# One stage list for all engines, or one list for each

### Which function is being tuned?

```python
def _L0_xattn_ref(...):          # 8 heads of 64, context of 64 keys
    sim = einsum('bihd,bjhd->bhij', q, k) * scale
    out = softmax(where(mask, sim, max_neg)) @ v @ W_o + b_o
def _L0_ffn_ref(...):            # 16 experts of 64, the best 4 by sigmoid
    scores_all = relu(einsum('btd,edh->bteh', x, keys))
    values_all = einsum('bteh,ehv->btev', scores_all, values)
    out = sum of the 4 selected, weighted
def _L1_xattn_ref(...):
    topv, topi = top_k(scores, 32);  probs = softmax(topv)
    # the result scales and shifts (FiLM) the input and output of
    # s4d(): a long convolution by rfft with a kernel K made of
    #   K = 2 * einsum('dn,dnl->dl', dC, exp(dtA * arange(L))).real
    # then layernorm, gelu(x @ W1) @ W2, residual
def _L1_ffn_ref(...):            # 8 experts, each takes a fixed number of tokens
    layernorm, gelu(x @ fc1) @ fc2, weighted
```

### What does the change do?

The one list gives way to four, one for TensorE, VectorE, ScalarE and GpSimd. Each holds stages that its engine had before, in another order. No stage's own instructions are altered. The lists are cut here to the first entries and to those that the prediction speaks of.

```diff
-SCHEDULE = [
-    (KERN, 0, "steps", 0), (KERN, 0, "steps", 1), (ATTEND, 0, "keys", 0), (KERN, 0, "centre", 0), (KERN, 0, "centre", 1),
...
-    (KERN, 0, "powers", 1), (ATTEND, 0, "attend", 4), (ATTEND, 0, "soften", 4), (KERN, 0, "phases", 3), (ATTEND, 0, "attend_out"),
-    (ATTEND, 0, "route"), (ATTEND, 0, "turn_route"), (ATTEND, 0, "attend_sum"), (MID, 0, "mlp", 0), (MID, 0, "mlp", 1),
-    (ATTEND, 0, "gates", 0), (ATTEND, 0, "gates", 1), (KERN, 0, "powers", 2), (ATTEND, 0, "gates", 2), (ATTEND, 0, "gates", 3),
-    (KERN, 0, "centre", 4), (ATTEND, 0, "spread"), (KERN, 0, "phases", 4), (KERN, 0, "centre", 5), (KERN, 0, "film_row"),
...
-]
+TENSOR_ORDER = [
+    (ATTEND, 0, "keys", 0), (KERN, 0, "centre", 0), (KERN, 0, "centre", 1), (KERN, 0, "centre", 2), (KERN, 0, "powers", 0),
...
+    (ATTEND, 0, "attend_out"), (ATTEND, 0, "route"), (ATTEND, 0, "turn_route"), (KERN, 0, "powers", 2), (KERN, 0, "centre", 4),
+    (MID, 0, "mlp", 0), (ATTEND, 0, "spread"), (MID, 0, "mlp", 1), (KERN, 0, "centre", 5), (KERN, 0, "powers", 3), (MID, 0, "text", 0),
...
+]
+VECTOR_ORDER = [
...
+    (ATTEND, 0, "soften", 1), (ATTEND, 0, "soften", 2), (ATTEND, 0, "soften", 3), (KERN, 0, "powers", 1), (KERN, 0, "bias"),
+    (ATTEND, 0, "soften", 4), (KERN, 0, "phases", 3), (ATTEND, 0, "attend_sum"), (KERN, 0, "powers", 2), (ATTEND, 0, "gates", 0),
+    (ATTEND, 0, "gates", 1), (ATTEND, 0, "gates", 2), (ATTEND, 0, "gates", 3), (KERN, 0, "phases", 4), (KERN, 0, "film_row"),
...
+]
+SCALAR_ORDER = [
...
+]
+GPSIMD_ORDER = [
...
+]
 def take(stages, order):
     for _, b, name, *t in order:
-        if name in stages:
-            stages[name](b, *t)
+        stages[name](b, *t)
...
-        def trips(eng, stages):
-            take(stages, SCHEDULE)
+        def trips(eng, stages, order):
+            take(stages, order)
```

More of the change, by code:

```diff
@@ new lines @@
+SCALAR_ORDER = [
+    (KERN, 0, "steps", 0), (KERN, 0, "steps", 1), (KERN, 0, "centre", 0), (KERN, 0, "centre", 1), (KERN, 0, "means"),
+    (KERN, 0, "phases", 0), (KERN, 0, "centre", 2), (KERN, 0, "powers", 0), (ATTEND, 0, "keys", 0), (KERN, 0, "phases", 1),
+    (KERN, 0, "centre", 3), (ATTEND, 0, "keys", 1), (KERN, 0, "phases", 2), (ATTEND, 0, "attend", 0), (ATTEND, 0, "keys", 2),
+    (ATTEND, 0, "attend", 1), (ATTEND, 0, "attend", 2), (ATTEND, 0, "attend", 3), (KERN, 0, "powers", 1), (ATTEND, 0, "attend", 4),
+    (KERN, 0, "phases", 3), (KERN, 0, "powers", 2), (ATTEND, 0, "gates", 0), (ATTEND, 0, "attend_out"), (ATTEND, 0, "turn_route"),
+    (KERN, 0, "bias"), (ATTEND, 0, "gates", 1), (KERN, 0, "centre", 4), (ATTEND, 0, "spread"), (KERN, 0, "phases", 4),
+    (KERN, 0, "powers", 3), (ATTEND, 0, "gates", 2), (KERN, 0, "centre", 5), (MID, 0, "text", 0), (KERN, 0, "phases", 5),
+    (KERN, 0, "powers", 4), (KERN, 0, "phases", 6), (KERN, 0, "powers", 5), (ATTEND, 1, "keys", 0), (ATTEND, 1, "keys", 1),
+    (MID, 0, "text", 1), (KERN, 0, "phases", 7), (ATTEND, 1, "attend", 0), (ATTEND, 0, "gates", 3), (ATTEND, 1, "keys", 2),
+    (KERN, 0, "powers", 6), (ATTEND, 1, "attend", 1), (ATTEND, 1, "attend", 2), (KERN, 0, "powers", 7), (KERN, 0, "kernel", 0),
+    (MID, 0, "rows", 0), (ATTEND, 1, "attend", 3), (MID, 0, "text", 2), (KERN, 0, "kernel", 1), (ATTEND, 1, "attend", 4),
+    (MID, 0, "weigh"), (KERN, 0, "kernel", 2), (KERN, 0, "kernel", 3), (KERN, 0, "kernel", 4), (KERN, 0, "kernel", 5),
+    (ATTEND, 1, "attend_out"), (ATTEND, 1, "gates", 0), (MID, 0, "rows", 1), (LAST, 0, "film", 0), (ATTEND, 1, "turn_route"),
+    (ATTEND, 1, "gates", 1), (ATTEND, 1, "spread"), (ATTEND, 1, "gates", 2), (LAST, 0, "film", 1), (ATTEND, 1, "gates", 3),
+    (LAST, 0, "transform"), (LAST, 0, "back", 0), (LAST, 0, "back", 1), (MID, 1, "text", 0), (LAST, 0, "back", 2), (LAST, 0, "back", 3),
+    (ATTEND, 2, "keys", 0), (ATTEND, 2, "keys", 1), (ATTEND, 2, "gates", 0), (MID, 1, "text", 1), (LAST, 0, "norm_ffn"),
+    (ATTEND, 2, "attend", 0), (LAST, 0, "hold"), (LAST, 0, "ffn"), (LAST, 0, "gelu", 0), (ATTEND, 2, "keys", 2), (ATTEND, 2, "attend", 1),
+    (LAST, 0, "gelu", 1), (LAST, 0, "gelu", 2), (ATTEND, 2, "attend", 2), (LAST, 0, "gelu", 3), (LAST, 0, "gelu", 4),
+    (LAST, 0, "gelu", 5), (LAST, 0, "gelu", 6), (LAST, 0, "gelu", 7), (ATTEND, 2, "attend", 3), (MID, 1, "weigh"),
+    (ATTEND, 2, "attend", 4), (ATTEND, 2, "attend_out"), (MID, 1, "rows", 0), (ATTEND, 2, "turn_route"), (LAST, 0, "scores", 0),
+    (LAST, 0, "scores", 1), (ATTEND, 2, "gates", 1), (MID, 1, "text", 2), (ATTEND, 2, "gates", 2), (LAST, 0, "route_experts"),
+    (LAST, 0, "turn_scores"), (MID, 1, "rows", 1), (LAST, 0, "scores_out"), (ATTEND, 2, "spread"), (LAST, 1, "film", 0),
+    (LAST, 1, "film", 1), (LAST, 0, "table"), (LAST, 1, "transform"), (LAST, 1, "back", 0), (LAST, 1, "hold"), (LAST, 1, "back", 1),
+    (LAST, 1, "back", 2), (MID, 2, "text", 0), (ATTEND, 2, "gates", 3), (MID, 2, "text", 1), (LAST, 1, "back", 3), (ATTEND, 3, "keys", 0),
+    (ATTEND, 3, "keys", 1), (LAST, 1, "norm_ffn"), (LAST, 1, "ffn"), (ATTEND, 3, "keys", 2), (ATTEND, 3, "attend", 0),
+    (LAST, 1, "gelu", 0), (LAST, 1, "gelu", 1), (ATTEND, 3, "attend", 1), (LAST, 1, "gelu", 2), (LAST, 1, "gelu", 3),
+    (LAST, 1, "gelu", 4), (LAST, 1, "gelu", 5), (LAST, 1, "gelu", 6), (ATTEND, 3, "attend", 2), (LAST, 1, "gelu", 7),
+    (ATTEND, 3, "attend", 3), (MID, 2, "rows", 0), (MID, 2, "weigh"), (ATTEND, 3, "attend", 4), (ATTEND, 3, "attend_out"),
+    (LAST, 1, "scores", 0), (MID, 2, "rows", 1), (ATTEND, 3, "gates", 0), (ATTEND, 3, "turn_route"), (LAST, 1, "scores", 1),
+    (MID, 2, "text", 2), (LAST, 1, "route_experts"), (ATTEND, 3, "gates", 1), (LAST, 1, "turn_scores"), (LAST, 2, "film", 0),
+    (ATTEND, 3, "spread"), (LAST, 1, "table"), (LAST, 2, "film", 1), (LAST, 1, "scores_out"), (LAST, 2, "transform"), (MID, 3, "text", 0),
+    (MID, 3, "text", 1), (LAST, 2, "back", 0), (ATTEND, 3, "gates", 2), (LAST, 2, "hold"), (LAST, 2, "back", 1), (LAST, 2, "back", 2),
+    (ATTEND, 4, "keys", 0), (ATTEND, 4, "keys", 1), (LAST, 2, "back", 3), (ATTEND, 3, "gates", 3), (ATTEND, 4, "keys", 2),
+    (LAST, 2, "norm_ffn"), (ATTEND, 4, "attend", 0), (LAST, 2, "ffn"), (ATTEND, 4, "attend", 1), (LAST, 2, "gelu", 0),
+    (LAST, 2, "gelu", 1), (LAST, 2, "gelu", 2), (LAST, 2, "gelu", 3), (LAST, 2, "gelu", 4), (LAST, 2, "gelu", 5),
+    (ATTEND, 4, "attend", 2), (LAST, 2, "gelu", 6), (LAST, 2, "gelu", 7), (MID, 3, "weigh"), (ATTEND, 4, "attend", 3),
+    (ATTEND, 4, "attend", 4), (MID, 3, "rows", 0), (ATTEND, 4, "attend_out"), (ATTEND, 4, "turn_route"), (LAST, 2, "scores", 0),
+    (LAST, 2, "scores", 1), (ATTEND, 4, "gates", 0), (LAST, 2, "route_experts"), (ATTEND, 4, "gates", 1), (LAST, 2, "turn_scores"),
+    (MID, 3, "rows", 1), (MID, 3, "text", 2), (LAST, 2, "scores_out"), (ATTEND, 4, "spread"), (LAST, 3, "film", 0), (LAST, 3, "film", 1),
+    (LAST, 2, "table"), (LAST, 3, "transform"), (LAST, 3, "back", 0), (LAST, 3, "back", 1), (ATTEND, 4, "gates", 2), (MID, 4, "text", 0),
+    (LAST, 3, "back", 2), (LAST, 3, "back", 3), (ATTEND, 5, "keys", 0), (MID, 4, "text", 1), (ATTEND, 5, "keys", 1),
+    (LAST, 3, "norm_ffn"), (LAST, 3, "ffn"), (LAST, 3, "hold"), (ATTEND, 5, "keys", 2), (ATTEND, 5, "attend", 0), (LAST, 3, "gelu", 0),
+    (LAST, 3, "gelu", 1), (ATTEND, 5, "attend", 1), (LAST, 3, "gelu", 2), (LAST, 3, "gelu", 3), (LAST, 3, "gelu", 4),
+    (LAST, 3, "gelu", 5), (ATTEND, 5, "attend", 2), (LAST, 3, "gelu", 6), (LAST, 3, "gelu", 7), (ATTEND, 5, "attend", 3),
+    (ATTEND, 5, "attend", 4), (ATTEND, 4, "gates", 3), (LAST, 3, "scores", 0), (MID, 4, "weigh"), (MID, 4, "rows", 0),
+    (MID, 4, "rows", 1), (ATTEND, 5, "attend_out"), (ATTEND, 5, "gates", 0), (ATTEND, 5, "turn_route"), (LAST, 3, "scores", 1),
+    (ATTEND, 5, "gates", 1), (MID, 4, "text", 2), (LAST, 3, "route_experts"), (LAST, 3, "turn_scores"), (ATTEND, 5, "spread"),
+    (LAST, 4, "film", 0), (LAST, 3, "table"), (LAST, 4, "film", 1), (LAST, 3, "scores_out"), (ATTEND, 5, "gates", 2),
+    (LAST, 4, "transform"), (LAST, 4, "hold"), (MID, 5, "text", 0), (MID, 5, "text", 1), (LAST, 4, "back", 0), (ATTEND, 5, "gates", 3),
+    (ATTEND, 6, "keys", 0), (LAST, 4, "back", 1), (LAST, 4, "back", 2), (LAST, 4, "back", 3), (ATTEND, 6, "keys", 1),
+    (LAST, 4, "norm_ffn"), (ATTEND, 6, "attend", 0), (LAST, 4, "ffn"), (ATTEND, 6, "keys", 2), (ATTEND, 6, "attend", 1),
+    (LAST, 4, "gelu", 0), (LAST, 4, "gelu", 1), (ATTEND, 6, "attend", 2), (LAST, 4, "gelu", 2), (LAST, 4, "gelu", 3),
+    (LAST, 4, "gelu", 4), (LAST, 4, "gelu", 5), (LAST, 4, "gelu", 6), (LAST, 4, "gelu", 7), (ATTEND, 6, "attend", 3),
+    (ATTEND, 6, "attend", 4), (ATTEND, 6, "gates", 0), (MID, 5, "weigh"), (ATTEND, 6, "attend_out"), (MID, 5, "rows", 0),
+    (ATTEND, 6, "turn_route"), (LAST, 4, "scores", 0), (MID, 5, "rows", 1), (LAST, 4, "scores", 1), (MID, 5, "text", 2),
+    (ATTEND, 6, "gates", 1), (LAST, 4, "route_experts"), (LAST, 4, "turn_scores"), (LAST, 5, "film", 0), (ATTEND, 6, "spread"),
```

(63 more changed lines are left out.)

353 lines of the change are left out of this document (173 added, 180 removed).

### What does the profiler show before the change?

The page is one execution under the profiler, slowest core; times in us unless marked ns, Lnnn a source line. Parts: engine busy times, 40 slices in busy tenths (PEclk is TensorE's granted clock), DMA queues, the critical chain, the costliest instruction groups (busy, mean ns, idle before and its releaser), DMA issues. The chain is left out here.

```text
span 1396.2 us, 17324 instructions
## 1 busy us (share of the span) xinstructions
PE 1192.2 (85%) x5149; PEld 694.9 (50%) x5149; DVE 928.4 (66%) x3415; ACT 476.3 (34%) x824; POOL 343.1 (25%) x603
## 2 busy tenths in 40 slices
PE   4666858999899799899989979999687539999997
PEld 3423433455456354545546535554363426667664
DVE  6668898778768777877877787888974581111110
ACT  3543531053324415225332531432414423322221
POOL 4225220023022203302322220330203222323332
PEclk9688978999899999999999999999897759999999
DMA  9102000200300300030030031021000135433321
GB/s 285 36 16 62 19 1 25 52 19 16 92 19 1 100 26 1 16 93 19 6 103 19 1 72 51 1 62 39 1 0 0 63 111 175 137 94 91 95 39 19
DMA packets 45351, 72.51 MB, mean 52 GB/s; under 512 B 8549, under 2 KB 27208, under 8 KB 45130
## 3 DMA queue, kind: packets, MB, share of 16 engines
q1 hardware_dynamic: 39114, 62.88, 15.4%
q0 software_dynamic: 6144, 8.52, 3.5%
HBM read 58.27 MB, written 13.07 MB: 51 GB/s over the span
## 5 line engine op out<-in xcount | busy, mean ns | idle before, releaser
L849 POOL TENSOR_SCALAR ve<-mv 128x2 f32<-128x2 f32 x74 | 17.1, 230 | 501.5 <-DVE mv L1120 501.4
L1703 PE MATMUL ps<-x,keys 128*128 128x512 f32 x256 | 128.3, 627 | 0.9 <-DVE hT L1214 0.6
L1878 PE MATMUL ps<-hT,values 128*128 128x512 f32 x256 | 119.8, 594 | 0.0
L2334 PE MATMUL experts_ps<-experts_yT,experts_fc 128*128 128x512 f32 x256 | 111.9, 595 | 1.2 <-ACT experts_yT L2259 1.2
L2346 PE MATMUL experts_ps<-experts_fc,experts_hT 128*128 128x256 f32 x512 | 112.0, 379 | 0.8 <-ACT experts_hT L2271 0.8
L1703 PE MATMUL ps<-zT_second,w 128*128 128x512 f32 x224 | 104.5, 600 | 6.3 <-ACT big L1641 6.2
L2346 PEld LDWEIGHTS experts_ps<-experts_fc,experts_hT 128*128 128x128 f32 x512 | 96.6, 190 | 14.6 <-ACT experts_hT L2271 1.6
L2243 DVE SCALAR_TENSOR_TENSOR experts_o<-experts_ps,experts_wh,experts_b2w 128x256 f32<-128x256 f32 x32 | 15.5, 484 | 128.6 <-PE experts_ps L2346 128.6
L1703 PE MATMUL ps<-w,big 128*128 128x256 f32 x448 | 99.1, 380 | 0.8 <-ACT big L1641 0.8
L2271 ACT ACTIVATE experts_hT<-experts_ps,experts_b 128x512 f32<-128x512 f32 x64 | 44.0, 687 | 155.3 <-PE experts_ps L2334 155.3
L1703 PEld LDWEIGHTS ps<-w,big 128*128 128x128 f32 x448 | 84.1, 190 | 13.3 <-ACT big L1641 1.6
(11 more groups left out here) (445 smaller groups left out, 2369.4 us busy)
## 6 DMA issues: line engine op xcount, KB each, us to landing
gT<-expert_gates SPq DMA_DIRECT2D x32, 512.0 KB, 7.6
experts_fc<-in_fc1T SPq DMA_DIRECT2D x8, 1024.0 KB, 5.3
experts_fc<-in_fc2T SPq DMA_DIRECT2D x8, 1024.0 KB, 9.1
xT<-in_xT SPq DMA_DIRECT2D x8, 512.0 KB, 3.5
x<-in_x SPq DMA_DIRECT2D x8, 512.0 KB, 3.5
expert_table<-tb SPq DMA_DIRECT2D x7, 528.0 KB, 6.5
out_x<-x SPq DMA_DIRECT2D x7, 512.0 KB, 5.7
w<-in_W SPq DMA_DIRECT2D x2, 1024.0 KB, 9.3
```

The lines of the kernel that those rows point to most:

```text
L849: nc.gpsimd.tensor_scalar(o, i, c, None, ALU.add).then_inc(*tick(*event))
L1703: last = nc.tensor.matmul(o, l, r_, start=start, stop=stop)
L1878: last = nc.tensor.matmul(bank("O2", k), S["values"][:, c, k * P:(k + 1) * P], hT[:, c % RING, :], start=(c == 0), stop=(c == HC - 1))
L2334: last = nc.tensor.matmul(g_bank(m), fc1[e % 3][:, k, m * P:(m + 1) * P], yT[e % 2][:, k, :], start=(k == 0), stop=(k == DC - 1))
```

### How long did it take before?

| | before |
|---|---|
| time, median of 3 runs | 1396.36 us (1394.72 to 1397.79) |
| the profiled execution's own time | 1397.99 us |
| its span | 1396.2 us |
| TensorE busy (PE) | 1192.2 us, 85% |
| VectorE busy (DVE) | 928.4 us, 66% |
| ScalarE busy (ACT) | 476.3 us, 34% |
| GpSimd busy (POOL) | 343.1 us, 25% |

### What was expected?

The prediction took TensorE, with the most work, to bound the layer part. Taps 6 us, clock 1 us and later trips 6 us sum to 13 us, so 1396.4 - 13 = 1383 us, within 1360 to 1403 us.

### Did it help?

The kernel now needs 0.66% less time.

| | before | after |
|---|---|---|
| time, median of 8 runs each | 1398.24 us (1394.72 to 1402.01) | 1388.08 us (1381.92 to 1391.7) |
| ratio after / before, 95% interval | | 0.9934 (0.9917 to 0.995) |
| the profiled execution's own time | 1397.99 us | 1384.74 us |
| its span | 1396.2 us | 1382.9 us |

A forecast was written before the change was run, and what follows sets the result against it.

The forecast's parts named there:

- all that can be won in the layers: Layer part: only TensorE's idle time, 148 us, and the cost of its lower clock in the first 250 us (0.83 against 0.98).
- The term of 1 us for the clock: First 250 us: TensorE's lower clock there was counted on to give back 1 us.
- The term of 6 us for taps taken sooner: Start: third filter taps made ahead of the gates and mlp 0 save 6 us of TensorE's 41.8 us tap waits.
- the one for the seven later sequences: From 250 to 1050 us: finer order takes perhaps a fifth of TensorE's largest waits, 30.8 us, so 6 us over seven trips.
- The way to the other side: Stages moved back on VectorE or ScalarE cost TensorE 2 us in each of seven trips; early gain 4 us, about 1406 us.

### Why was the prediction near in its sum, and wrong in its terms?

The prediction was 1383 us (1360 to 1403), made of 6 us from taps that come sooner in the start, 1 us from the clock there, and 6 us from shorter waits in the seven later trips. Measured were 1388.08 us against 1398.24 us, ratio 0.9934 (0.9917 to 0.995), about 9 us less than before. That the sum came so near is luck: two of its terms were too large, one was too small, and a fourth, from a stage that moved on GpSimd, was not in it.

The main cause, worth somewhat under half of the gain, is the clock of TensorE between 50 and 70 us. Before, TensorE stood idle for 5.00 us ahead of the first attention scores, waiting for a tile from ScalarE, and ran the products behind at half clock: 3.78, 6.83 and 3.78 us. With the new order the gap is 1.08 us and they take 1.98, 3.63 and 1.98 us; the mean granted clock from 50 to 70 us went from 0.57 to 0.91. With the old order and 36 transposes in the gap whose result nobody reads the kernel took 1392.76 us against 1397.14 us, ratio 0.9973 (0.9962 to 0.9984): the clock alone, with no stage moved, gives 4.4 us. The lower clock is put off and shortened, not removed: in that run it was 0.57 from 60 to 68 us, and with the new order 0.79. The Trainium skill ("TensorE: Matmul & The Clock Gate", Part 1) calls the throttled state the default and says that activity releases it; the traces agree in the mean from 50 to 70 us, with 0.57 around the empty gap and 0.83 around the filled one.

Point by point:

- The prediction saw all that can be won in the layers in TensorE's idle time and in its lower clock of the first 250 us. That held, and the start was the right place: with the new order in the start alone the kernel took 1388.6 us against 1397.22 us, ratio 0.9944 (0.9924 to 0.9965), and the lead of 9 us reached there was still 9 us when the layers ended.
- The term of 1 us for the clock was mis-sized: it is 4.4 us. The prediction took the clock as a mean over 250 us (0.83 against 0.98 behind them) and did not look for the products that run at half of it behind a gap.
- The term of 6 us for taps taken sooner was mis-sized. It was taken from the waits ahead of all passes, 41.8 us, while the taps that it names as moved forward are those of the third pass, and TensorE's wait for these was 2.88 us. With the third taps alone moved the kernel took 1394.0 us against 1397.22 us, ratio 0.9986 (0.9971 to 1.0002), and its trace is 1.9 us ahead throughout. With the whole change the total of 41.8 us fell to 37.2 us only.
- The step that failed is the one for the seven later sequences, of whose largest waits "a finer order can take perhaps a fifth", 6 us. With the new order behind the start alone the kernel took 1398.98 us against 1397.22 us, ratio 1.0016 (0.9998 to 1.0034): no gain. In that trace the token search does start 4.0 us sooner, and the first expert's product behind it takes 16.94 us in place of 13.97 us, at half clock for longer. That is one execution; how often it is so stays open.
- The way to the other side, in which stages that were moved back make the later sequences slower and eat the early gain, did not come about: the lead of the start was kept. (Its time, 1406 us, also lay outside the range of 1360 to 1403 us.)
- A second reading, made from both traces after the result, failed too: VectorE waited 5.20 us for the bias product, and moving that stage alone gave 1397.47 us against 1397.22 us, ratio 1.0006. VectorE then waited for the next scores in its place, 6.70 us where it had been 3.25 us, and these came no sooner.

Three moves come together in the short gap. GpSimd's third growth terms no longer run beside VectorE's second phases: with that stage alone moved, two VectorE steps fell from 2.28 and 1.96 us to 0.75 and 1.23 us, the scores started 2.28 us sooner, and the kernel took 1393.01 us against 1397.14 us, ratio 0.9968 (0.9953 to 0.9983). But the gap was still 2.36 us there, and the products behind it slow again. The other two are read from the trace only: ScalarE copies the first keys at 40.7 us in place of 16.1 us, and TensorE takes the product that needs them behind the centring of the gate weights in place of ahead of it. TensorE's work ahead of the first scores begins 0.9 us later, and it ends at 51.3 us in place of 48.6 us, close to the tile it waits for. Most of that shift is not the order but the clock again: the same three products take 1.88, 3.76 and 2.27 us there in place of 0.96, 3.05 and 1.97 us, as the half clock lasts longer. That the two moves bring this about is not shown.

The terms measured one by one, in their traces' leads at the last sequence, are 5.2 us for the clock, 1.9 us for the taps and 2.5 us for GpSimd, 9.6 us together beside 9.1 us of the new start. They were not run together, and the filled gap and GpSimd's move act on the same idle stretch, so the agreement is not a proof that they add.

### What carries over to other kernels?

Ahead of shortening TensorE's waits, look at what each costs behind it: compare the durations of equal matmuls along the timeline, and where they double behind a gap, the gap can cost half of the time that those products take, beside its own length. Dead work in the gap, with nothing else changed, prices this: 4.4 us here. A total of waits is not a price either: of 41.8 us of waits for taps, the stage that was moved forward bore on 2.88 us. A wait of an engine that another wait outlasts is worth nothing, however long it is; move the stage alone and see whether the next event comes sooner. The times of the same event in two traces, from the start to the end, show in one table where a gain is made and whether it is kept.

### What did the runs show of the hardware?

A gap of 2.36 us on TensorE was followed by products at half clock (6.83 us for the bias product), gaps of 1.08 and 0.16 us at the same place were not (3.63 us). With the gap of 0.16 us the clock fell all the same a little later, to 0.57 from 60 to 68 us, though TensorE had been busy 7.84 of the 8 us ahead of that: a TensorE that the profile shows as busy can lose its clock.

VectorE's step with one input and a constant, 128x1024 in fp32, took 0.75 us alone and 2.28 us while GpSimd multiplied two tiles. The Trainium skill ("SBUF — State Buffer", section "SBUF: two separate sides") tells of a port pair that VectorE and GpSimd share as an exclusive lock; the trace agrees in so far as VectorE's step became three times as long beside GpSimd's, whose own 128x1024 product took 2.75 us there. GpSimd's product ended at 44.75 us, and VectorE's step, which had begun 1.73 us ahead of that, ended 0.55 us behind it.

Behind the token search, in which TensorE does little, the first expert's product took 13.97 us in six traces and 16.86 and 16.94 us in two. So in these traces about 3 us of the kernel's end depend on when the clock comes back, whatever was won in the layers.
